# Peridynamic attention and ternary MLP on one core: the placement tables moved, and the start of the first batch regrouped

**Profiler page.** The page is one execution under the profiler, slowest core; times in us unless marked ns, Lnnn a source line. Parts: engine busy times, 40 slices in busy tenths (PEclk is TensorE's granted clock), DMA queues, the critical chain, the costliest instruction groups (busy, mean ns, idle before and its releaser), DMA issues.

```text
span 2179.6 us, 47206 instructions
## 1 busy us (share of the span) xinstructions
PE 2040.2 (94%) x20438; PEld 849.8 (39%) x20438; DVE 1828.5 (84%) x2349; ACT 2011.6 (92%) x1428; POOL 1905.6 (87%) x600
## 2 busy tenths in 40 slices
PE   5667779999999999999999999999999999999887
PEld 1113234343434444343444434343443434344453
DVE  6787888989989898998989899898989889898521
ACT  5999999999999999999999999999999999999211
POOL 7999999999999999999999999999999999999000
PEclk9999999999999999999999999999999999999998
DMA  4002514152332516142251514224152523315250
GB/s 184 1 25 38 104 30 91 46 101 56 67 75 40 93 40 107 50 83 65 39 98 31 108 50 83 69 45 102 30 94 49 93 64 57 81 35 98 52 100 10
DMA packets 561359, 146.32 MB, mean 67 GB/s; under 512 B 531072, under 2 KB 548608, under 8 KB 560640
## 3 DMA queue, kind: packets, MB, share of 16 engines
q1 hardware_dynamic: 561152, 143.30, 32.6%
HBM read 88.15 MB, written 46.73 MB: 62 GB/s over the span
## 4 chain that ended last, share of the span: by engine, by line
PE 50%; ACT 34%; POOL 5%; DVE 5%; issue 4%; DMA 2%; SPq 0%; POOLq 0%; DVEq 0%
ACT zv L822 16%; ACT zp L822 14%; PE W L1050 12%; PE LB L947 11%; PE LD L947 10%; POOL zp L507 5%; PE W L1014 4%; PE W L1062 3%; PE W L1037 3%; PE W L990 2%; PE PD L990 2%; ACT hid L851 2%; DVE zv L596 1%; PE PD L904 1%; PE PA L904 1%
## 5 line engine op out<-in xcount | busy, mean ns | idle before, releaser
L596 DVE SCALAR_TENSOR_TENSOR zv<-pair,relR,PA 128x992 f32<-128x992 f32 (+7 forms) x1008 | 1187.1, 1214 | 24.0 <-PE LB L947 22.5
L507 POOL TENSOR_TENSOR zp<-dsub,pair 128x2016 f32<-128x2016 f32 (+8 forms) x272 | 984.5, 3638 | 67.0 <-DVE dsub L574 38.1
L822 ACT ACTIVATE zp<-zp 128x1856 f32<-128x1856 f32 (+8 forms) x512 | 916.2, 1789 | 14.1 <-POOL zp L507 13.3
L822 ACT ACTIVATE zv<-zv 128x1856 f32<-128x1856 f32 (+8 forms) x512 | 915.5, 1788 | 0.1
L947 PE MATMUL LD<-zp,ctr 128*32 128x496 f32 (+7 forms) x4032 | 520.5, 580 | 38.5 <-ACT th L827 20.0
L947 PE MATMUL LB<-zv,ctr 128*32 128x496 f32 (+7 forms) x4032 | 522.5, 581 | 23.5 <-ACT zv L822 20.6
L507 POOL TENSOR_TENSOR zp<-pair,dsub 128x2048 f32<-128x2048 f32 (+7 forms) x128 | 475.8, 3717 | 12.3 <-PE LD L947 12.3
L507 POOL TENSOR_TENSOR zp<-dshift,pair 128x2032 f32<-128x2032 f32 (+6 forms) x112 | 414.8, 3703 | 29.6 <-PE LD L947 28.6
L1050 PE MATMUL W<-hid,h1t 128*128 128x512 f32 x512 | 248.0, 614 | 1.2 <-ACT hid L851 0.7
L1050 PE MATMUL W<-hid,h2t 128*128 128x512 f32 x512 | 242.6, 610 | 0.0
L947 PEld LDWEIGHTS LD<-zp,ctr 128*32 128x32 f32 x4032 | 113.1, 110 | 292.3 <-issue 184.8
(11 more groups left out here) (114 smaller groups left out, 1788.6 us busy)
## 6 DMA issues: line engine op xcount, KB each, us to landing
band<-band_scratch SPq DMA_DIRECT2D x128, 512.0 KB, 4.7
band_scratch<-ev SPq DMA_DIRECT2D x128, 256.0 KB, 3.7
dshift<-dsub SPq DMA_DIRECT2D x16, 512.0 KB, 4.3
band_scratch<-logit SPq DMA_DIRECT2D x4, 1152.0 KB, 13.1
shift_buf<-gmax SPq DMA_DIRECT2D x32, 130.0 KB, 2.4
xTp<-in_xT SPq DMA_DIRECT2D x16, 256.0 KB, 4.6
xTv<-shift_buf SPq DMA_DIRECT2D x16, 256.0 KB, 3.4
xTv<-in_xT SPq DMA_DIRECT2D x16, 256.0 KB, 2.6
```

Source lines behind the costliest of these rows:

```text
L507: pool.tensor_tensor(o, first_in, second_in, ALU.subtract).then_inc(zp_ready, 1)
L596: ins = dve.scalar_tensor_tensor(out=z[:, i, :, 0:w], in0=pair_at(par, BOND, lag, [[T, 2], [1, w]]), scalar=relR[:, 63 - lag:64 - lag], in ...
L822: act.activation(z, z, ACT.Gelu, bias=0.0, scale=sign).then_inc(g_ready, 1)
```

**Starting point.**

| | us |
|---|---|
| median of three runs (2182.89 to 2183.53) | 2183.16 |
| the profiled execution | 2181.3 |
| its span | 2179.6 |
| busy: TensorE 94% | 2040.2 |
| busy: ScalarE 92% | 2011.6 |
| busy: GpSimd 87% | 1905.6 |
| busy: VectorE 84% | 1828.5 |

**Task.**

```python
# x: 16 batches x 512 positions x 128; 16 heads, BD = 16, HS = 8, 64 lags
disp = (x @ W_disp).reshape(B, T, nh, bd).transpose(0, 2, 1, 3)
val  = (x @ W_val).reshape(B, T, nh, hs).transpose(0, 2, 1, 3)
strain = windows(disp, 64) - disp[:, :, :, None, :]
bond_act    = gelu(strain @ W_strain + rel_emb @ W_pos)       # exact gelu
bond_logits = (bond_act @ W_bond)[..., 0]
damage_act  = gelu(strain @ W_dmg + b_dmg)
damage      = sigmoid((damage_act @ W_dmg_out)[..., 0] + b_dmg_out[0])
weights = softmax(where(mask, bond_logits - 10 * damage, -inf))
out = einsum('bntd,bntde->bnte', weights, windows(val, 64))
x = layernorm(x + out.reshape(B, T, C) @ W_cproj)
h = silu(lin(x, w1)) * lin(x, w2)        # 128 -> 512
h = gelu(lin(h, h1)); h = gelu(lin(h, h2))   # 512 -> 512, twice
x = layernorm(x + lin(h, w3))            # 512 -> 128
```

**Patch.** Every item of the tables gets another half-slot. The output projection of a batch goes from V2+13 to V1+56, the transpose ahead of its MLP from V2+23 to V2+7, the last product of the MLP from V3+18 and V3+20 (its two halves) to V3+3. The gate products take W0 and the up products W1, instead of alternating. For batch 0 alone the second half of the damage projection goes to the bank LB, which is empty then, and TensorE doesn't wait for VectorE to have read the first half out of PD. Five of the ten loads that the set-up waits for are issued from ScalarE's queue instead of SyncE's.

```diff
--- before.py
+++ after.py
@@ -59,45 +59,45 @@
 STEP = 2 * NSLOT
 V1, V2, V3, V4 = STEP, 2 * STEP, 3 * STEP, 4 * STEP
 PE_MLP = {
-    "yT": V2 + 23, "gate0": V2 + 24, "up0": V2 + 24, "gate1": V2 + 26, "up1": V2 + 26, "gate2": V2 + 32,
-    "up2": V2 + 32, "gate3": V2 + 36, "up3": V2 + 36, "h1_0": V2 + 42, "h1_1": V2 + 46, "h1_2": V2 + 51,
-    "h1_3": V2 + 58, "h2_0": V2 + 63, "h2_1": V3 + 7, "h2_2": V3 + 12, "h2_3": V3 + 15, "mlpout": V3 + 18,
+    "yT": V2 + 7, "gate0": V2 + 11, "up0": V2 + 11, "gate1": V2 + 14, "up1": V2 + 14, "gate2": V2 + 16,
+    "up2": V2 + 16, "gate3": V2 + 19, "up3": V2 + 19, "h1_0": V2 + 22, "h1_1": V2 + 22, "h1_2": V2 + 25,
+    "h1_3": V2 + 33, "h2_0": V2 + 46, "h2_1": V2 + 52, "h2_2": V2 + 58, "h2_3": V3 + 1, "mlpout": V3 + 3,
 }
 PE_MLP_SECOND = {
-    "h1_0": V2 + 42, "h1_1": V2 + 48, "h1_2": V2 + 55, "h1_3": V2 + 63, "h2_0": V3 + 2, "h2_1": V3 + 8,
-    "h2_2": V3 + 15, "h2_3": V3 + 15, "mlpout": V3 + 20,
+    "h1_0": V2 + 22, "h1_1": V2 + 23, "h1_2": V2 + 28, "h1_3": V2 + 34, "h2_0": V2 + 50, "h2_1": V2 + 55,
+    "h2_2": V3 + 1, "h2_3": V3 + 1, "mlpout": V3 + 3,
 }
 PE_ATT = {
-    "cproj": V2 + 13, "maxT": V1 + 10, "maxTT": V1 + 12, "maxB": V1 + 13, "val0": V1 + 28, "ev0a": V1 + 21,
-    "ev0b": V1 + 22, "ev1a": V1 + 24, "ev1b": V1 + 24, "ev2a": V1 + 26, "ev2b": V1 + 31, "ev3a": V1 + 34,
-    "ev3b": V1 + 34, "val1": V1 + 52, "heads0": V1 + 38, "heads1": V1 + 57,
+    "cproj": V1 + 56, "maxT": V1 + 8, "maxTT": V1 + 16, "maxB": V1 + 21, "val0": V1 + 24, "ev0a": V1 + 26,
+    "ev0b": V1 + 26, "ev1a": V1 + 29, "ev1b": V1 + 30, "ev2a": V1 + 30, "ev2b": V1 + 32, "ev3a": V1 + 33,
+    "ev3b": V1 + 37, "val1": V1 + 39, "heads0": V1 + 38, "heads1": V1 + 46,
 }
-PE_BLOCK = [V1 + 38, V1 + 39, V1 + 43, V1 + 46, V1 + 57, V1 + 60, V2 + 7, V2 + 7]
-PE_PROJ = [-STEP + 38, -STEP + 52, -STEP + 58, -STEP + 59]
+PE_BLOCK = [V1 + 38, V1 + 38, V1 + 42, V1 + 42, V1 + 46, V1 + 46, V1 + 53, V1 + 53]
+PE_PROJ = [-STEP + 44, -STEP + 47, -STEP + 57, -STEP + 57]
 BANK = {
-    "yT": 0, "gate0": 0, "up0": 1, "gate1": 1, "up1": 0, "gate2": 1, "up2": 0, "gate3": 1, "up3": 0, "h1_0": 1,
-    "h1_1": 1, "h1_2": 0, "h1_3": 1, "h2_0": 0, "h2_1": 1, "h2_2": 0, "h2_3": 1, "mlpout": 1, "cproj": 2, "maxT": 3,
-    "maxTT": 3, "maxB": 3, "val0": 3, "val1": 2, "ev0a": 2, "ev0b": 3, "ev1a": 2, "ev1b": 3, "ev2a": 2, "ev2b": 3,
-    "ev3a": 3, "ev3b": 2, "heads0": 2, "heads1": 2,
+    "yT": 0, "gate0": 0, "up0": 1, "gate1": 0, "up1": 1, "gate2": 0, "up2": 1, "gate3": 0, "up3": 1, "h1_0": 0,
+    "h1_1": 1, "h1_2": 0, "h1_3": 0, "h2_0": 1, "h2_1": 0, "h2_2": 1, "h2_3": 0, "mlpout": 1, "cproj": 2, "maxT": 3,
+    "maxTT": 2, "maxB": 2, "val0": 3, "val1": 3, "ev0a": 2, "ev0b": 3, "ev1a": 3, "ev1b": 2, "ev2a": 3, "ev2b": 2,
+    "ev3a": 3, "ev3b": 3, "heads0": 2, "heads1": 2,
 }
 ACT_AT = {
-    "tanh": [8, 19, 24, 33, 40, 48, 56, V1 + 1], "copy_max": V1 + 15, "exp": V1 + 23, "yT": V2 + 25,
-    "gate": [V2 + 26, V2 + 29, V2 + 36, V2 + 41], "h1": [V2 + 46, V2 + 53, V2 + 59, V3 + 2],
-    "h2": [V3 + 13, V3 + 15, V3 + 20, V3 + 22],
+    "tanh": [9, 15, 24, 32, 40, 47, 57, V1 + 1], "copy_max": V1 + 20, "exp": V1 + 27, "yT": V2 + 11,
+    "gate": [V2 + 14, V2 + 16, V2 + 18, V2 + 21], "h1": [V2 + 26, V2 + 31, V2 + 31, V2 + 47],
+    "h2": [V2 + 58, V3 + 2, V3 + 5, V3 + 5],
 }
 DVE_AT = {
-    "combine": [12, 21, 28, 36, 45, 52, 59, V1 + 5],
-    "group_max": [V1 + 5, V1 + 5, V1 + 5, V1 + 5, V1 + 6, V1 + 7, V1 + 8, V1 + 9], "lag_max": V1 + 16,
-    "subtract": [V1 + 20, V1 + 20, V1 + 20, V1 + 20, V1 + 22, V1 + 23, V1 + 23, V1 + 24],
-    "evict_a": [V1 + 27, V1 + 32, V1 + 34, V1 + 40], "evict_b": [V1 + 29, V1 + 33, V1 + 38, V1 + 40],
-    "normalise": [V1 + 55, V2 + 17], "residual": V2 + 19, "norm1": V2 + 25,
-    "gate": [V2 + 30, V2 + 33, V2 + 39, V2 + 45], "mlp_residual": V3 + 26, "norm2": V3 + 28,
-    "copy_a": [-STEP + 63, -STEP + 63], "copy_d": [-STEP + 54, -STEP + 63], "proj": [-STEP + 46, -STEP + 58],
-    "values": [V1 + 34, V1 + 58],
+    "combine": [12, 20, 31, 37, 44, 52, 62, V1 + 4],
+    "group_max": [V1 + 6, V1 + 7, V1 + 7, V1 + 8, V1 + 8, V1 + 9, V1 + 9, V1 + 9], "lag_max": V1 + 18,
+    "subtract": [V1 + 27, V1 + 28, V1 + 28, V1 + 28, V1 + 29, V1 + 29, V1 + 29, V1 + 29],
+    "evict_a": [V1 + 31, V1 + 35, V1 + 37, V1 + 39], "evict_b": [V1 + 31, V1 + 36, V1 + 37, V1 + 42],
+    "normalise": [V1 + 49, V1 + 61], "residual": V1 + 63, "norm1": V2 + 10,
+    "gate": [V2 + 17, V2 + 19, V2 + 22, V2 + 25], "mlp_residual": V3 + 11, "norm2": V3 + 13,
+    "copy_a": [-STEP + 63, -STEP + 63], "copy_d": [-STEP + 50, -STEP + 56], "proj": [-STEP + 50, -STEP + 53],
+    "values": [V1 + 31, V1 + 48],
 }
 SCALE_AT = [9, 12, 15, 19, 23]
 SCALE_LAG = 3
-POOL_AT = {"rstd1": V2 + 22, "rstd2": V3 + 28}
+POOL_AT = {"rstd1": V2 + 8, "rstd2": V3 + 12}
 
 COUNTED_BY_BLOCKS = ("heads0", "heads1")
 LAST_STAGE = 3
@@ -322,13 +322,8 @@
             load(wvec[:, 0:1], W_bond)
             load(wvec[:, 1:2], W_dmg_out)
             load(wvec[:, 2:3], col(b_dmg))
-            load(wvec[:, 3:19], W_strain)
-            load(wvec[:, 19:35], W_dmg)
             load(wdt, W_dispT.rearrange("(a p) c -> p a c", p=P))
-            load(wposr[:, :], W_pos)
-            load(relt[:, :], relT)
             load(xTp[:, :], xT[:, 0:T])
-            load(boraw[:, :], col(b_dmg_out).partition_broadcast(P).rearrange("p a b -> p (a b)"))
 
             late = lambda dst, src: sp.dma_start(dst, src).then_inc(weights_in, 16)
             late(wval[:, :], W_val)
@@ -567,11 +562,13 @@
             def copy_projection(b, buf, i):
 
                 dve.wait_ge(proj_ready, 4 * b + i + 1)
-                dve.tensor_copy(pair_row(buf, DMG, 1 - i), PD[:, :]).then_inc(d_copied, 1)
+                bank = LB if b == 0 and i == 1 else PD
+                dve.tensor_copy(pair_row(buf, DMG, 1 - i), bank[:, :]).then_inc(d_copied, 1)
 
             def copy_d(b, buf, i):
 
-                dve.tensor_scalar(dsub[buf][:, 1 - i, :], PD[:, :], cols[:, 2:3], None, ALU.add).then_inc(dsub_ready, 1)
+                bank = LB if b == 0 and i == 1 else PD
+                dve.tensor_scalar(dsub[buf][:, 1 - i, :], bank[:, :], cols[:, 2:3], None, ALU.add).then_inc(dsub_ready, 1)
 
             for i in range(2):
                 copy_projection(0, 0, i)
@@ -879,6 +876,14 @@
                             gelu(BOND, c)
                     others(2 * k + 1)
 
+            def load(dst, src):
+                act.dma_start(dst, src).then_inc(setup_in, 16)
+
+            load(boraw[:, :], b_dmg_out.rearrange("(a b) -> a b", b=1).partition_broadcast(P).rearrange("p a b -> p (a b)"))
+            load(wvec[:, 3:19], W_strain)
+            load(wvec[:, 19:35], W_dmg)
+            load(wposr[:, :], W_pos)
+            load(relt[:, :], relT)
             act.wait_ge(pool_const, POOL_CONSTS)
             act.activation(th[:, 0:1], mhalf[:, 0:1], ACT.Gelu, bias=0.0)
             act.wait_ge(dve_const, DVE_ALL)
@@ -893,7 +898,10 @@
 
                 kind, half, bank = ((DMG, 1, PD[:, :]), (DMG, 0, PD[:, :]), (BOND, 0, PA[:, 0, :]), (BOND, 1, PA[:, 1, :]))[i]
                 if i == 1:
-                    pe.wait_ge(dsub_ready, 2 * b + 1)
+                    if b == 0:
+                        bank = LB[:, :]
+                    else:
+                        pe.wait_ge(dsub_ready, 2 * b + 1)
                 elif b > 0:
                     if i == 0:
                         pe.wait_ge(xp_in, 16 * b)
```

**Estimate beforehand.** The prediction took ScalarE, busy 124.57 of 125 us, to bound the steady iterations. It summed +1 (two more gelus), -3 (set-up) and -7 (behind the last slot) to -9 us, giving 2174 us, range 2165 to 2182.

**After the run.** Slower: a run takes 2.6% more time than it did.

The kernel takes 2240.41 us (2240.2 to 2241.14) against 2183.16 before: slower, ratio 1.0263 with an interval of 1.024 to 1.0286. The forecast was 2174 us.

The account below looks back on a forecast made before the run.

Parts of the forecast that it names:

- -3 in the set-up: Set-up: second half of the projection in LB about -2 us, loads on two queues -1 us.
- -7 behind the last slot: After the last slot: -5 us for the start of batch 15's MLP, -2 us for gate and up banks.
- +1 in the iterations: Before the last slot: ScalarE gets two more gelus of the MLP, about 0.5 us each, +1 us.
- another order of the items costs the iterations nothing: Steady iterations: ScalarE, without gaps, bounds them and keeps the same instructions, so another order can't shorten an iteration.
- The strongest way to the other side: Full iterations: a badly placed item stalls ScalarE 0.9 us in each of 14, +13 us, 2187 us; chance of slower 0.07.
- the first product of the weights: After the last slot: gates and first hidden layer ahead of the bands delay batch 15's exponential by about 6 us.
- the last product of batch 14's MLP: After the last slot: batch 15's MLP, which follows batch 14's last product, starts 5 us sooner.
- the rest: After the last slot: gate and up no longer wait for one another's bank, -2 us.
- The 11 us in that sum: After the last slot: products leaving the later part and a little overlap, put at -11 us.
- some 20 products: After the last slot: products that leave the later part, with a little overlap about 0.45 us each or more.
- the loads on two queues: Set-up: VectorE's 1.78 us wait for the last load shrinks with two queues, -1 us.
- the second bank: Set-up: with the projection's second half in LB VectorE reads on without a break, about -2 us.

**Why the prediction was wrong.**

It forecast 2174 us, 9 us faster, as the sum of three parts: -3 in the set-up, -7 behind the last slot, +1 in the iterations. Measured: 2240.41 us against 2183.16. In the two traces the parts are -4.4, -7.6 and +71.8 us.

**The step that failed: another order of the items costs the iterations nothing.** The prediction reasoned that ScalarE bounds an iteration with 124.57 of 125 us busy, that its instructions are the same, and that "GpSimd and VectorE have room". It didn't ask about TensorE, whose 124.21 us stood in the same row, and it looked for room in the first iterations, where TensorE was busy for 91.87 of 124 us. In the steady ones TensorE was shown nearly as full as ScalarE. That ScalarE was the bound was right: with eight of TensorE's products for each iteration left out of the kernel before (estimated at 7 us, from 12 passes in 5.32 us and two passes for each product), its sixteen iterations fell only from 2001.0 to 1993.6 us. But a second engine with little spare time, whose sums the first one must read, makes the order matter.

**The main cause: TensorE is late for ScalarE's tanh in the middle of the iteration, since the first hidden layer's products now stand ahead of it, beside the attention's end.** An iteration has 64 half-slots and eight groups of sums, and ScalarE reads each finished group of damage sums with one tanh. The sixteen products of the first hidden layer moved from half-slots 42 to 63 to half-slots 22 to 34, where the broadcast of the maxima, the products of the weights and the values are too. TensorE took 60.6 us from its first sum of the third group to that of the seventh before the change, and takes 73.6 us now. The last sum of the fifth group began 2.3 us after its gelu before the change and begins 4.1 us after it now, and the tanh at half-slot 40, the same place as before, waited 1.83 us. ScalarE's next gelu followed that tanh, at 872.46 us, and so it was late too. In some ten iterations these waits grew from 3.1 to 50.1 us, and the iteration from 125.7 to 130.3 us. With half of the first hidden layer's products left out of the changed kernel, the lag is 0.5 us, the waits are 13.2 us and the kernel takes 2179.82 us, 60.6 less. With as many products of the second hidden layer left out, which stand later, it takes 2223.41 us, 17 less. So it is the place of the work that counts, not only its amount. No sum overtakes a late product in the trace: the sum at 870.82 us starts behind a product of the weights at 869.73. The Trainium skill (TensorE: Matmul & The Clock Gate, Step-by-step: what each phase is for) says that matmuls stay in program order and that only weight loads are pulled ahead, and the trace agrees.

The 60.6 us are not all the price of the crowding, as a kernel with less work is faster anyway. With the same half of the first hidden layer left out of both kernels, the changed one takes 2179.82 us and the one before 2165.26, and its iterations are 24.0 us longer (2017.6 and 1993.6) in place of 71.8. So 47.8 of the 71.8 us go with the crowded products. The other 24.0 us are the new order's without them.

**A part of the same loss: the bands come too late.** The weights go to DRAM and come back as eight bands, through two buffers, so the third read is issued only when TensorE has done the first band product. Two rows of TensorE before the change, and the read after it:

```profile
847.42 0.63 PE L1014 MATMUL W<-band,vpad 128*32 128x64 f32 x32
...
858.14 0.63 PE L1014 MATMUL W<-band,vpad 128*32 128x64 f32 x32
```
```profile
872.79 0.36 SPq L373 DMA_DIRECT2D band<-band_scratch  x1
```

From the first to the third band product TensorE took 10.7 us before (847.42 to 858.14). After the change the first begins at 871.65, its end releases the read at 872.79, which lands 5.6 us later, and TensorE had come to the third by 878.0 and waited until 878.43. The store of the last weights, whose product moved from half-slot 34 to 37, stands ahead of that read in the queue and was issued at 871.65 as well. TensorE waited 13.9 us for bands in ten iterations. With each band read half as large (eight of the sixteen heads read), the kernel took 2208.33 us, 32 less, and the sixth tanh's waits fell from 17.8 to 0.9 us, while the fifth waited as before. The parts overlap: 60.6 and 32 are more than the 57 us lost. With the first hidden layer halved TensorE still waited 8.6 us for bands in those ten iterations, and the sixth tanh waited in only two of them.

**The strongest way to the other side** was named as a stall of ScalarE in each full iteration, with 0.9 us and 2187 us. The mechanism was the right one, but the iterations grew by 4.6 us each, and its chance was put at 0.07. The prediction took it that ScalarE had no gaps before the change (they were 0.3 us, once an iteration) as a sign that it would have none after it, though those gaps depend on eight deadlines in each iteration that TensorE has to meet.

**What was right, and where luck was in it.** Behind the last slot -7 was forecast and 158.2 to 150.6 us measured. Counted from the start of the last sum, the first product of the weights comes 4.4 us later (forecast 6), the last product of batch 14's MLP 6.4 us sooner (forecast 5), and the rest is 1.2 us shorter (forecast 2). The 11 us in that sum were not worked out, though: "some 20 products" at 0.45 us are 9, and the 0.45 us are for a pass, of which each product has two. Behind the first product of the weights the two hidden layers of batch 14 had 64 passes before and have 44 now, so ten of their products left, and all eight gate and up products with them. That these came to 10.8 us is in part luck. The set-up began 4.4 us sooner and not 3: the loads on two queues gave 2.6 us (first projection product at 13.19, now at 10.63) where 1 was forecast, and the second bank 1.9 where 2 was. But with the set-up's changes alone the last sum came only 2.4 us sooner, and the kernel took 2178.87 instead of 2180.94 us.

**What stays open.** Where the 24.0 us come from that the changed order costs with the first hidden layer halved in both kernels was not separated. The tanh waits over the whole kernel are 19.7 us there and 3.6 in the kernel before with the same cut, so most of it is again at the tanh, and the distances between the gates may be a part (TensorE waited 3.7 us for them in ten iterations of the changed kernel). The mixture of the new attention places with the old MLP places took 2441.41 us with a new conflict, and moving two band products by two half-slots mostly put a wait for VectorE in the place of that for the bands (2246.99 us). Whether the traffic of the band reads or their place was what the shorter reads relieved is therefore not shown either.

**What to carry to other kernels.**

When two engines are both nearly full, write down the deadlines at which one reads what the other makes, and how late each is met before the change; a new order is safe only if the lag stays under what the deadline allows. An engine's busy share over an iteration says nothing of a stretch of it: look for heavy items that meet in the slots ahead of a deadline. Judge such a move with kernels in which some of the crowded work is left out, at two places, and in the kernel before as well: the first difference tells crowding from amount, the second tells how much of the loss the crowding explains.

**What the runs showed that had not been expected.**

- Not every wait of TensorE cost time. With half of the first hidden layer left out of the changed kernel (2179.82 us), TensorE waited 30.7 us for VectorE's combination in the 1300 us window, against 7.9 us in the changed kernel (2240.41 us), and the kernel was fast all the same, as ScalarE's tanh waits were 13.2 us and not 50.1.
- Asking for a late result half a slot later moves the wait and saves nothing. With three of ScalarE's eight tanh instructions half a slot later, the fifth waited 0.66 us in place of 1.83, the seventh 1.78 us in place of none, and the kernel took 2239.35 us.
- With eight products (estimated at 7 us) taken out of each iteration of the kernel before, ScalarE stayed busy for 1299.36 of 1300 us. TensorE's busy time fell from 1291.71 to 1246.01 us, 46 us where the ten iterations had lost an estimated 70, so its busy share before had hidden some room. The Trainium skill (Perfetto Trace Analysis, Identifying the Most-Contended Engine) says that for ScalarE the busy share is a fair measure of how close an engine is to its roofline, and that for TensorE the busy share of its matmuls is not a good one. The runs agree.
- Moving one VectorE item and one TensorE item by two half-slots each, beside the later band products, cost 39 us (2246.99 to 2285.67 us). The single moves tried out of the new order made a wait elsewhere.
